# Graph attention on one core: the value products of a group move into one block in the second step, over three PSUM banks

**Profile.** How to read it: one execution, slowest core, us unless ns; L and a number is a source line. 1 busy time by engine, 2 the same in 40 slices (tenths; PEclk the granted TensorE clock), 3 DMA queues, 4 the chain that set the end, 5 groups by cost and what they waited for, 6 DMA issues and landing times.

```text
span 611.9 us, 19112 instructions
## 1 busy us (share of the span) xinstructions
PE 601.7 (98%) x5882; PEld 532.3 (87%) x5882; DVE 556.9 (91%) x2559; ACT 475.7 (78%) x1878; POOL 374.0 (61%) x393
## 2 busy tenths in 40 slices
PE   9989999999999999999999999999999999999995
PEld 7868989899898988989889898998989889898895
DVE  5887999999899999999999999998999999999997
ACT  3988886788778878787788867887788787877891
POOL 3675765746657466573757647466574765737752
PEclk9999999999999999999999999999999999999998
DMA  8220121312203131031310313122031310313102
GB/s 262 109 71 2 24 110 42 121 51 79 93 0 120 51 120 52 0 120 51 120 51 15 114 42 120 51 73 98 0 120 51 120 51 0 120 51 104 53 2 104
DMA packets 30695, 44.99 MB, mean 74 GB/s; under 512 B 1232, under 2 KB 28368, under 8 KB 30672
## 3 DMA queue, kind: packets, MB, share of 16 engines
q1 hardware_dynamic: 30672, 44.70, 21.5%
HBM read 32.11 MB, written 12.58 MB: 73 GB/s over the span
## 4 chain that ended last, share of the span: by engine, by line
PE 92%; DVE 4%; ACT 2%; issue 0%; DMA 0%; POOLq 0%; POOL 0%; SPq 0%; DVEq 0%
PE ps_proj L789 30%; PE ps_proj L799 16%; PE ps_scores L834 14%; PE ps_proj L809 13%; PE ps_scores L825 8%; PE ps_oT L852 5%; PE ps_oT L809 4%; PE ps_proj L852 2%; DVE neg_logits L492 2%; ACT probs L359 1%; DVE abs_max L500 0%; DMA xT_raw<-in_xT 0%; DVE row_scale L513 0%; DVE v L543 0%; PE ps_proj L771 0%
## 5 line engine op out<-in xcount | busy, mean ns | idle before, releaser
L359 ACT ACTIVATE probs<-neg_logits,neg_max 128x128 f32<-128x128 f32 x768 | 299.4, 399 | 81.1 <-DVE neg_max L492 81.1
L286 POOL TENSOR_TENSOR probs<-probs,row_scale 128x512 f32<-128x512 f32 x192 | 203.9, 1066 | 213.7 <-DVE row_scale L513 213.4
L492 DVE CUSTOM_DVE_ANT_0 neg_logits<-ps_scores,neg_adj 128x128 f32<-128x128 f32 x768 | 166.0, 286 | 1.3 <-PE ps_scores L825 1.3
L359 ACT ACTIVATION_READ_ACCUMULATOR probs<-neg_logits,neg_max 128x1 f32 x768 | 150.8, 196 | 0.0
L500 DVE TENSOR_REDUCE abs_max<-neg_logits 128x4 f32<-128x512 f32 x192 | 126.2, 676 | 0.0
L378 ACT COPY probs_T<-ps_scores 128x512 f32<-128x512 f32 x189 | 96.8, 596 | 23.0 <-PE ps_scores L834 22.9
L834 PE MATMUL ps_scores<-ident,probs 128*128 128x128 f32 x768 | 91.8, 273 | 1.7 <-DVE neg_max L492 1.7
L834 PEld LDWEIGHTS ps_scores<-ident,probs 128*128 128x128 f32 x768 | 86.4, 141 | 5.8 <-DVE neg_max L492 2.6
L492 DVE DVE_READ_ACCUMULATOR2_ANT neg_max<- 128x1 f32 x768 | 63.8, 83 | 0.1
L276 POOL TENSOR_TENSOR x_rows<-x_rows,bo_rows 128x384 f32<-128x384 f32 x60 | 59.0, 1016 | 0.0
L291 POOL TENSOR_TENSOR xT_lo<-xT_raw,xT_hi 128x512 fp32r<-128x512 f32 x45 | 57.1, 1300 | 0.0
(11 more groups left out here) (95 smaller groups left out, 1104.9 us busy)
## 6 DMA issues: line engine op xcount, KB each, us to landing
xT_raw<-in_xT SPq DMA_DIRECT2D x15, 768.0 KB, 5.7
x_rows<-in_x SPq DMA_DIRECT2D x15, 768.0 KB, 4.7
out<-y SPq DMA_DIRECT2D x15, 768.0 KB, 3.6
adj_raw<-in_adj SPq DMA_DIRECT2D x16, 256.0 KB, 3.7
xT_raw<-in_xT SPq DMA_DIRECT2D x3, 256.0 KB, 4.2
x_last<-in_x SPq DMA_DIRECT2D x1, 768.0 KB, 6.3
out<-y_last SPq DMA_DIRECT2D x4, 192.0 KB, 2.0
wv_raw<-in_wvT SPq DMA_DIRECT2D x1, 576.0 KB, 7.4
```

The costliest lines, as they stand in the source:

```text
L286: nc.gpsimd.tensor_tensor(e, e, row_scale[:, u % E_RING].unsqueeze(2).to_broadcast([P, HC, N]), ALU.mult).then_inc(probs_scaled, 1)
L359: last = nc.scalar.activation(probs[:, r, h], neg_logits[:, u % A_RING, h], ACT.Exp, scale=-1.0, bias=neg_max[:, r, h:h + 1], accum_out=ex ...
L492: last = nc.vector.tensor_tensor_reduce(out=neg_logits[:, u % A_RING, h], in0=ps_scores[h][:, b * N:(b + 1) * N], in1=neg_adj[:, b], scale ...
```

**Starting point.**

| what | value |
|---|---|
| median of three runs | 614.04 us |
| the profiled execution's own time | 613.79 us |
| its span in the trace | 611.9 us |
| granted TensorE clock, mean | 0.997 of full |
| TensorE matmul busy | 601.7 us (98%), 5882 instructions |
| TensorE's share of the chain that ended last | 92% |
| VectorE busy | 556.9 us (91%) |
| ScalarE busy | 475.7 us (78%) |
| GpSimd busy | 374.0 us (61%) |

**Computes.**

```python
q = (x @ Wq.T).reshape(B, N, 12, 32)
k = (x @ Wk.T).reshape(B, N, 12, 32)
v = (x @ Wv.T + bv).reshape(B, N, 12, 32)
a = jnp.einsum('bnhd,bmhd->bhnm', q, k) * 384 ** -0.5 + adj[:, None, :, :]
pad_mask = jnp.all(a == 0, axis=-1)
a = jnp.where(pad_mask[..., None], -jnp.inf, a)
a = jnp.nan_to_num(jax.nn.softmax(a, axis=-1))
o = jnp.einsum('bhnm,bmhd->bnhd', a, v).reshape(B, N, 384)
out = layernorm(x + o @ Wo.T + bo)      # eps 1e-5, no scale, no shift
```

**Change tried.** Groups 2 to 15 run the value products of the group before (all three chunks) as one block at the head of the second step. Before, chunks 0 and 1 stood at the head of the first step, ahead of the scores, and chunk 2 at the head of the second. The three chunks now go to three banks (`ps_oT`, `ps_proj[2]`, `ps_proj[1]`), `probs_T` has 12 places in place of 8, the banks of the v and output projections are permuted, and their waits with them. ScalarE rounds the next group's `xT` in the second step of every group, which VectorE did. The diff, cut where it only passes arguments on or renames:

```diff
--- before.py
+++ after.py
@@ -26,7 +26,7 @@
     STEPS = NC
     SCALE = float(HID) ** -0.5
-    A_RING, E_RING, PT_RING = 4, 12, 8
+    A_RING, E_RING, PT_RING = 4, 12, 12
     WARM_UP, FILL = 10, 3
     assert N == P and HC * N == 512 and GB * N == 512
@@ -88,8 +88,8 @@
         ps_oT = psum("ps_oT", [P, 512])
         ps_proj = [psum(f"ps_proj{i}", [P, 512]) for i in range(3)]
         QK_BANK = (0, 1, 0, 1, 2, 0)
-        V_BANK = (1, 2, 0, 1)
-        OUT_BANK = (2, 0, 1, 2)
+        FIRST_V_BANK, V_BANK = (1, 2, 0, 1), (0, 2, 1, 2)
+        OUT_BANK = (0, 1, 2, 0)
         w_first_loaded = {w: sem(f"w{w}_first_loaded") for w in "qk"}
@@ -157,18 +157,29 @@
         def oT_bank(g, c):
-            return ps_proj[2] if c == 1 and not known(g, 0) and not known(g, GROUPS - 1) else ps_oT
+            return ps_oT if c == 0 or one_by_one(g) else ps_proj[3 - c]
+        def one_by_one(g):
+            return known(g, 0) or known(g, GROUPS - 1)
+        def v_bank(g, b):
+            return ps_proj[(FIRST_V_BANK if known(g, 0) else V_BANK)[b]]
         def out_bank(b, nxt):
             return ps_oT if b == 3 and nxt else ps_proj[OUT_BANK[b]]
+        def last_out_bank(b):
+            return ps_proj[OUT_BANK[b + 1]] if b < 3 else ps_scores[0]
         def value_chunks(g, s, prev2, prev, cur):
+            block = prev2 and cur
             if s == 0:
-                return [(g - 1, 0), (g - 1, 1)] if prev2 and cur else [(g - 1, 1)] if prev else []
+                return [(g - 1, 1)] if prev and not block else []
             if s == 1:
-                return [(g - 1, 2)] if prev else []
+                return [(g - 1, c) for c in range(STEPS)] if block else [(g - 1, 2)] if prev else []
             return []
         def bodies(engine, first_group, body):
@@ -370,11 +381,9 @@
             def copy_probs_T(g, u):
                 act.wait_ge(transposed, at(g, UNITS, u))
-                if u == 0 and not known(g, 0):
-                    act.wait_ge(values_done, at(g - 1, STEPS, STEPS - 1))
-                if u == 2 * GB:
-                    act.wait_ge(values_done, at(g, STEPS, 0))
+                if u % GB == 0 and not known(g, 0):
+                    act.wait_ge(values_done, at(g - 1, STEPS, u // GB))
                 nc.scalar.copy(probs_T[:, u % PT_RING].rearrange("p h n -> p (h n)"), ps_scores[u % GB][:]) \
                     .then_inc(probs_T_done, 1)
@@ -384,11 +393,11 @@
                     act.wait_ge(out_product, at(g - 1, GB, GB - 1))
                 nc.scalar.copy(oT_hi[:, oT_slot(g, c)], oT_bank(g, c)[:]).then_inc(oT_hi_done, 1)
-            def first_round_xT(kc):
+            def round_xT(g, kc):
                 if kc == 0:
-                    act.wait_ge(xT_loaded, 16)
-                    act.wait_ge(v_product, GB)
+                    act.wait_ge(xT_loaded, g * 16)
+                    act.wait_ge(v_product, at(g - 1, GB, GB - 1))
                 nc.scalar.copy(xT_hi[:, kc], xT_raw[:, kc]).then_inc(xT_hi_done, 1)
             def first_group():
@@ -415,7 +424,7 @@
                 exp_unit(0, 2 * GB - 1, False)
                 for kc in range(NC):
-                    first_round_xT(kc)
+                    round_xT(1, kc)
                 round_oT(0, 0, first=True)
                 exp_unit(0, 2 * GB, False)
                 exp_unit(0, 2 * GB + 1, False)
@@ -453,6 +462,9 @@
                         exp_unit(g, GB * s + 3, prev)
                         if s == 0:
                             copy_qk(g, 5)
+                        if s == 1 and nxt:
+                            for kc in range(NC):
+                                round_xT(g + 1, kc)
                         if s == 2 and nxt:
                             copy_qk(g + 1, 1)
@@ -540,14 +552,7 @@
                     dve.wait_ge(rows_loaded, 32)
                 if b == 0 and not known(g, 0):
                     dve.wait_ge(values_done, at(g - 1, STEPS, STEPS - 1))
-                nc.vector.tensor_tensor(v[:, b], ps_proj[V_BANK[b]][:, 0:HID], bv_rows[:], ALU.add).then_inc(v_done, 1)
-            def round_xT(g, kc):
-                if kc == 0:
-                    dve.wait_ge(xT_loaded, g * 16)
-                    dve.wait_ge(v_product, at(g - 1, GB, GB - 1))
-                nc.vector.tensor_copy(xT_hi[:, kc], xT_raw[:, kc]).then_inc(xT_hi_done, 1)
+                nc.vector.tensor_tensor(v[:, b], v_bank(g, b)[:, 0:HID], bv_rows[:], ALU.add).then_inc(v_done, 1)
             def first_probs_T(u):
                 dve.wait_ge(transposed, at(0, UNITS, u))
...
@@ -750,9 +754,6 @@
                         v_copy(g, 3)
                     if cur:
                         scale_of_rows(g, GB * s + 2)
-                    if nxt and cur and s == 1:
-                        for kc in range(NC):
-                            round_xT(g + 1, kc)
                     if cur and (nxt or s != 1):
                         inverse_of_sums(g, GB * s + 3)
             bodies(dve, first_group, body)
...
@@ -813,9 +814,9 @@
             def scores(g, c, prev):
                 pe.wait_ge(qk_copied, at(g, 2 * NC, 2 * c + 1))
-                if c == 2:
-                    pe.wait_ge(probs_T_done, at(g, UNITS, GB - 1))
+                if c == 2 or prev:
+                    pe.wait_ge(probs_T_done, at(g, UNITS, GB * (c - 1) - 1))
                 if c or prev:
                     pe.wait_ge(logits_done, at(g, UNITS, GB * c - 1))
                 for b in range(GB):
@@ -838,14 +839,15 @@
                 pe.wait_ge(probs_T_done, at(g, UNITS, GB * c + GB - 1))
                 if c == 0:
                     pe.wait_ge(v_done, at(g, GB, GB - 1))
-                pair = c < 2 and not known(g, 0) and not known(g, GROUPS - 1)
-                if pair:
+                if one_by_one(g):
+                    if not very_first:
+                        pe.wait_ge(oT_lo_done, at(g, STEPS, c - 1))
+                elif c == 0:
                     pe.wait_ge(y_done, at(g - 1, GB, GB - 1))
-                elif c == 2 and not known(g, 0) and not known(g, GROUPS - 1):
-                    pe.wait_ge(oT_lo_done, at(g, STEPS, 0))
-                elif not very_first:
-                    pe.wait_ge(oT_lo_done, at(g, STEPS, c - 1))
+                else:
+                    pe.wait_ge(qk_copied, at(g + 1, 2 * NC, 5 - c))
                 for b in range(GB):
                     for h in range(HC):
                         ch = (c * HC + h) * HD
@@ -853,7 +855,7 @@
                                          probs_T[:, (GB * c + b) % PT_RING, h], start=True, stop=True)
                 last.then_inc(values_done, 1)
-            def first_half(g, s, nxt, outs=(1, 2, 3)):
+            def first_half(g, s, prev2, nxt, outs=(1, 2, 3)):
                 if s == 0:
                     pe.wait_ge(qk_copied, at(g, 2 * NC, 0))
@@ -861,13 +863,17 @@
                     pe.wait_ge(qk_copied, at(g, 2 * NC, 1))
                     project_qk(g, 3)
                 if s == 1:
-                    for b in range(3):
-                        pe.wait_ge(qk_copied, at(g, 2 * NC, 3 + b))
+                    pe.wait_ge(qk_copied, at(g, 2 * NC, 5))
+                    project_v(g, 0)
+                    for b in (1, 2):
+                        if prev2:
+                            pe.wait_ge(oT_lo_done, at(g - 1, STEPS, b))
                         project_v(g, b)
                 if s == 2:
                     for b in outs:
                         if b < 3:
-                            pe.wait_ge(v_done, at(g, GB, b + 1))
+                            pe.wait_ge(v_done, at(g, GB, (0, 2, 3)[b]))
                         elif nxt:
                             pe.wait_ge(oT_lo_done, at(g - 1, STEPS, NC - 1))
@@ -880,24 +886,23 @@
             def second_half(g, s, prev2, nxt):
                 if s == 0:
+                    if prev2:
+                        pe.wait_ge(y_done, at(g - 2, GB, 2))
+                    project_qk(g, 4)
                     pe.wait_ge(qk_copied, at(g, 2 * NC, 2))
-                    if prev2:
-                        pe.wait_ge(oT_lo_done, at(g - 1, STEPS, 1))
-                    project_qk(g, 4)
-                    pe.wait_ge(qk_copied, at(g, 2 * NC, 3))
                     project_qk(g, 5)
                 if s == 1:
-                    pe.wait_ge(v_done, at(g, GB, 0))
+                    pe.wait_ge(v_done, at(g, GB, 1))
                     project_v(g, 3)
                     if nxt:
-                        pe.wait_ge(v_done, at(g, GB, 1))
+                        pe.wait_ge(v_done, at(g, GB, 0))
                         pe.wait_ge(w_lo_done["o"], 1)
                         pe.wait_ge(oT_lo_done, at(g - 1, STEPS, NC - 1))
                         project_out(g - 1, 0, out_bank(0, nxt))
                 if s == 2 and nxt:
                     for i in range(2):
-                        pe.wait_ge(y_done, at(g - 1, GB, 1 + i))
+                        pe.wait_ge(y_done, at(g - 1, GB, i))
                         project_qk(g + 1, i)
```

(17 more changed lines are left out.)

**Effect.** New time over old: 1.018, so slower.

The changed kernel takes 624.95 us (median of six runs, 624.77 to 625.57) against 613.9 us for the kernel before on the same chip. The ratio is 1.018, with a 95% interval of 1.017 to 1.019, so the change costs 11.05 us. The forecast was 623.8 us in a range of 620.5 to 627.5.

What follows compares the result with a forecast made beforehand. TensorE, busy 98% of the span, was taken to bound the kernel. A stall of 0.8 us less 0.11 us saved is 0.69 us, times 14 groups 9.7 us, giving 623.8 us, range 620.5 to 627.5.

Steps and rivals of the forecast that it cites:

- What bounds it: Whole kernel: TensorE, busy 98% of the span, bounds it; its losses add to the time, timely VectorE-ScalarE moves do not.
- The stall: Ahead of chunk 0's scores, groups 2 to 15: TensorE idles about 0.8 us awaiting ScalarE's query copy.
- The saving: Value products, groups 2 to 15: three chunks in one block take 2.78 us in place of 2.89, 0.11 us less.
- The sum: Groups 2 to 15: 0.8 - 0.11 = 0.69 us net loss each, times 14 groups 9.7 us.
- No other new wait: Elsewhere in the kernel: banks and places release values early enough, VectorE's logits start right at the scores' end, ScalarE's casts nearly fit.
- The worry that the exponentials make the copy late: ScalarE, third step: were its casts late, exponentials and then the query copy would slip, the stall growing by some tenths.

**Why the prediction was right.**

The kernel became slower, 624.95 us against 613.9, because TensorE, which was busy 98% of the span, lost the work that stood between the projection of the queries of a group's first chunk and the scores that read them. The scores need ScalarE's copy of that projection out of PSUM. Before, two chunks of value products (1.88 us) ran while it was made. With them moved to the second step TensorE idles there in each of groups 2 to 15: 11.9 us in 14 waits, all on that copy, 1.73 us from the last projection pass to the scores where 0.80 us is the step without a wait. With other projection work put into the gap and everything else of the change kept, the kernel took 612.23 us; with the two chunks alone put back, 614.0 us against 614.07 for the kernel before.

- **What bounds it.** That what TensorE loses adds to the time, and that work moved between VectorE and ScalarE does not, held: TensorE's busy time stayed (601.7 and 601.1 us) while the span grew by 11.9 us, 0.9 of them at its very start, ahead of the first projection. With the rounding put back on VectorE the time was 624.85 us.
- **The stall, mis-sized.** The scores were to start 0.1 us after the copy's end, an estimate with no row behind it, which made the stall 0.8 us. The direction and the cause were right; the term was short. The copy ended where it was to end, 1.48 us after the start of the last projection pass (1.50 before), at 344.82. The scores started at 345.07, 0.25 us later, and the excess over the normal step is 0.93 us. The profile's end of a copy is not yet the moment at which a waiting engine goes on. By the Trainium skill, page "Perfetto Trace Analysis", section "DVE / Act Engine Instruction", the end that is reported is the moment of the write's acknowledgement, and the semaphore's update becomes visible to all engines only after it. The trace agrees in that 0.22 us pass between the copy's end and the first weight load of the scores (345.04). How much of them the signal takes, it doesn't show.
- **The saving.** One block of three chunks of value products was to cost 2.78 us in place of 2.89. It cost 2.76, and the kernel with the gap filled is 614.07 - 612.23 = 1.84 us faster than before, 0.13 us for each of 14 groups. Most of it is one border fewer between values and scores: a chunk took 0.90 us with another chunk behind it, and 0.98 or 1.01 us with the scores behind it. Why such a border costs 0.08 to 0.11 us is not shown. The Trainium skill says on the page "TensorEngine Tiling (Array Packing)", section "Key Properties", that a change of tiling mode drains TensorE. The trace agrees only in part: where the operands' shapes change there is an extra (0.80 us from projection, 128x128, to values, 128x32; 0.70 from projection pass to pass), but the first projection pass behind the transposes, with 128x128 on both sides, took 340.54 - 339.77 = 0.77 us as well.
- **The sum.** Forecast was 0.8 - 0.11 = 0.69 us for a group, 9.7 us in all. The time from one group to the next grew by 0.93 - 0.13 = 0.80 us on the mean, which is 11.2 us for 14 groups; the last group's wait is 0.19 us shorter, so some 11.0 us, against 11.05 measured.
- **No other new wait.** This held. The one other wait of any size, of the transposes on VectorE's logits, is 1.7 us in two times in both kernels. ScalarE's rounding was to end before the third step's first logits, or nearly. It ends later, and the first exponential starts right behind it (372.45), while VectorE began those logits at 371.50; but it delays nothing that TensorE waits for, for the time and the wait for the queries are the same with the rounding on VectorE.
- **The worry that the exponentials make the copy late.** The last of them ended at 344.26 and the copy started at 344.25, in the same moment in which the product came (344.20), so the trace alone could not tell which held it. With the copy ahead of the exponentials ScalarE idled 1.44 us for the product, the copy started as long after the last projection pass as before (0.90 against 0.91 us), and the scores still waited 0.86 us. That kernel took 630.68 us, 5.7 more, because the last exponentials came later and VectorE's logits with them. It is the chain product, copy, scores that sets the stall.

**What to carry to other kernels.**

Work between a product and the consumer of its copied result is cover, even if it looks like it only delays the consumer: before moving it, add up the way in, the copy and the way out (here 0.91 us from the start of the last pass to the copy, 0.57 and 0.25, 1.73 in all), take off the step that the bounding engine needs anyway (0.80), and ask what of the rest it will see. Merging like work saved 0.13 us here, and baring one round trip cost 0.93 us; when other ready work went into the gap the saving was kept and the round trip was covered (612.23 us). That kernel also moved as much work up behind it, so that the next consumer kept its distance; whether this was needed is not shown. Moving a copy ahead on the helping engine does not shorten a chain that waits for the product; it only delays what stands behind it, here by 5.7 us of the kernel's time.

**What the runs showed of the hardware.**

Two figures were not expected. From the end of ScalarE's copy to the start of the matmul that waited for it went 0.25 us, two and a half times the estimate. And with 14 idle stretches of about 0.9 us the granted clock was 0.999 in the changed kernel, 0.997 before, at the upper of its two levels (2.4 GHz) in both.
